# Mixed attention, Laplacian and expert kernel on one core: a new order of the work of all engines, with two output groups of PSUM banks exchanged

## The chip, the cores and the metric

The kernel runs on one core of a Trainium2 chip (trn2). The metric is the device time of one execution in microseconds (us), lower is better. Three timed runs of the kernel before gave 1138.33 us in the median (1136.92 to 1138.8).

## The reference

All data are fp32. For each of B = 8 batches `x` is 512 x 512 (512 time steps by 512 channels).

- Conditioning: `h = (x.T @ w[subject])` for the batch, a 512 x 512 x 512 product.
- Attention (RWKV style): `h` is mixed with its neighbour in time, with one weight vector for each of V, K, R and G, and each mixture is multiplied with a 512 x 512 matrix. With 16 heads of 32 channels, `y = (R K' * decay) V + R @ state`, where the state is carried from chunk to chunk. `y` is normalized by head, scaled, multiplied with `gelu(G)` and projected with Wo. `x1 = x + that`.
- Laplacian: `du = zX * lap_x(x1) + zY * lap_y(x1) + zR * x1 * (1 - x1)`, with reflected borders.
- Experts: top-1 router with 8 experts and a capacity of 512 tokens each over the `du` rows; `out = x1 + gate * (relu(du W1 + b1) W2 + b2)`.

## The kernel before, in words

Every engine has its own program, written out by hand, and semaphores tie them together (`s_...`, one wait each). `attention_bodies` (L342) calls `body(b)` of each engine for b = 0, 1, a hardware loop for b = 2 to 6, then 7, 8 and 9. In body b the projections and the attention of batch b run, the output product of batch b - 1 (its tail end), and the router work of batch b - 2. After the bodies the expert stage runs.

PSUM has eight banks of 128 x 512 fp32, `LOW[0..3]` and `HIGH[0..3]`.

- **TensorE, body (L650).** `project` (L472) multiplies in fp32r, each product as three (`split_product`, L458: high x high, high x low, low x high), 48 matmuls for a projection. V goes to HIGH, K and R to LOW, then `output_product(b - 1)` (L494, Wo) to LOW, which waits until ScalarE has copied R out of LOW, then G to HIGH. Then `du_transpose(b - 2)` (L510), 16 transposes of the Laplacian, and `logits` (L531), four groups of four products with 8 columns, which need the transposes copied to SBUF by ScalarE. Three of these groups stand ahead of `scores(b, 0)`, one behind it.
- **The chunks.** Four chunks c of 128 time steps: `scores` (L555; 16 products with 32 x 128 weights, head group i to bank HIGH[i]), `k_transpose`, `from_scores(c - 1)` (L621; 16 products with 128 x 32 weights), `cond_tile` (L464; the conditioning of batch b + 1, 4 fp32 products of 512 columns), `variance(c - 1)` (L636), `state_product` (L593) and `from_state` (L611; each four full 128 x 128 products, of which only the four diagonal 32 x 32 blocks are wanted). In the last chunk `cond_tile` comes first, and `from_scores(3)` closes the batch right behind `from_state(3)`.
- **The state.** VectorE masks the 128 x 512 product with `blk` (`state_step`, L1268), POOL multiplies the old state with its decay (`state_decay`, L1492), and VectorE adds the two. `st_new` and `st_old` share memory with the two buffers `mixed`.
- **ScalarE and VectorE** make the 16 mixed tiles of a batch (4 for each projection): `h_scaled` (L825, ScalarE), `mixed_tile` (L1124, VectorE), `mix_high` (L838, ScalarE), `mixed_low` (L1132, VectorE). A ring of four tiles feeds the projections, and the buffer `xw` of the conditioning lies in the same memory, so the loads of batch b + 1 (L380, L381) wait for the G projection to have used each tile (`used_wait`, L305).
- **Normalization**: `squares` (L1022), `variance`, `deviation` (L1032), `divide` (L1295), `affine` (L1043), POOL's `z_product` (L1498), `z_high` (L1039), `z_low` (L1289). The tails of chunks 2 and 3 run in the next body. In chunk c = 2 ScalarE does `affine(b, 0)` ahead of `squares(b, 1)` (L1003 to L1006).
- **Laplacian and router**: `laplacian` (L1145, VectorE) with `lap_factor` (L888, ScalarE) and `vertical` (L1466, POOL) for four row tiles in LAP_ORDER; in bodies 2 to 7 they stand in the tile pairs 10 to 14, behind the K projection. The router (L1177) has part 0 ahead of the first masks and part 1 in chunk 0. POOL's `scatter` (L1516) writes the rows with four indirect DMAs ahead of `state_decay(1)`.
- **SyncE (L405)** loads `x1h` for batch b - 1 when the Laplacian of b - 2 is finished, then `xw`, then stores and copies the halo rows.

## Time and profile before

| | |
|---|---|
| timed runs | 1138.33 us median, 1136.92 to 1138.8 |
| the profiled execution, its time | 1136.9 us |
| its span from first to last instruction | 1135.1 us |
| mean granted TensorE clock | 0.931 of full |
| PE busy | 1007.9 us (89%) |
| DVE, ACT, POOL busy | 695.9, 549.2, 260.0 us |
| start of the V projection of b = 1, 2, 3, 4, 5, 6, 7 | 117.1, 208.4, 313.1, 419.4, 525.5, 630.0, 732.9 us |
| first expert work of PE | 917.7 us |

PE is TensorE's matmuls, DVE is VectorE, ACT is ScalarE, POOL is GpSimd, SP is SyncE. A row of the timeline reads: start, duration, engine, line, operation, output <- inputs, shape, count, and in brackets how long the engine had been idle and who released it. fp32 matmuls appear as two records each (so four products are x8), and one fp32r matmul is one record.

### The profile page before, as it was taken

The page shows a single profiled execution, that of the slowest core. Times are in us where ns is not written, and L with a number is a line of the kernel's source. Part 1 is how long each engine was busy: PE and PEld are TensorE (multiplying, and loading weights), DVE is VectorE, ACT ScalarE, POOL GpSimd, SP SyncE. Part 2 cuts the span into 40 slices and gives each one's busy share as a digit, 9 for nine tenths or more (in the row PEclk, how much of TensorE's full clock was granted, in tenths as well). Part 3 has the DMA queues.
Part 4 walks back from the last instruction along what each step waited for, and adds up shares of the span by engine and source line. Part 5 has one row for each costly group of instructions (what it writes and reads, how often), then busy time and mean ns, then how long its engine had stood idle before and what let it go on. Part 6 is the DMA issues. An engine that isn't in the chain of part 4 may idle for free.

```text
span 1135.1 us, 16842 instructions
## 1 busy us (share of the span) xinstructions
PE 1007.9 (89%) x6080; PEld 771.3 (68%) x6080; DVE 695.9 (61%) x1180; ACT 549.2 (48%) x934; POOL 260.0 (23%) x182
## 2 busy tenths in 40 slices
PE   5899999999999999999999999999748369999992
PEld 2676786777577758766785777587636358877882
DVE  2765644674767666666757675757786625575541
ACT  3764844862483357427733852584252324443430
POOL 0004111120311131132113210412332503333432
PEclk9899999998999899989989999999767579999997
DMA  8019103004100400320050004001206174748642
GB/s 269 8 61 385 40 24 108 1 1 167 39 0 24 151 28 0 106 97 0 0 166 37 0 0 166 38 0 61 71 16 225 56 260 84 222 94 246 127 63 37
DMA packets 38971, 98.77 MB, mean 87 GB/s; under 512 B 5922, under 2 KB 6178, under 8 KB 34834
## 3 DMA queue, kind: packets, MB, share of 16 engines
q1 hardware_dynamic: 30066, 70.82, 18.1%
q0 software_dynamic: 8864, 27.40, 9.7%
q8 instruction: 26, 0.43, 0.2%
q14 instruction: 15, 0.12, 0.0%
HBM read 58.23 MB, written 35.78 MB: 83 GB/s over the span
## 4 chain that ended last, share of the span: by engine, by line
PE 54%; DVE 13%; ACT 11%; issue 11%; DMA 5%; POOL 3%; SPq 1%; ACTq 0%; DVEq 0%; POOLq 0%
PE bank L460 12%; PE bank L462 11%; PE bank L461 11%; PE bank L469 6%; PE bank L541 3%; DMA w_raw<-in_w 3%; DVE mix_lo L1135 2%; PE bank L572 2%; ACT yc L1048 2%; PE bank L597 2%; PE bank L631 2%; POOL slots L1522 2%; PE bank L639 2%; DVE att L1257 1%; ACT kr L884 1%
## 5 line engine op out<-in xcount | busy, mean ns | idle before, releaser
L460 PE MATMUL bank<-mix_hi,p_hi 128*128 128x512 f32 x384 | 150.6, 392 | 2.7 <-issue 2.0
L462 PE MATMUL bank<-mix_hi,p_lo 128*128 128x512 f32 x384 | 150.2, 391 | 0.0
L461 PE MATMUL bank<-mix_lo,p_hi 128*128 128x512 f32 x384 | 150.2, 391 | 0.0
L469 PE MATMUL bank<-xw 128*128 128x512 f32 x224 | 110.0, 636 | 0.4 <-DMA xw<-in_wcond 0.4
L1502 POOL TENSOR_TENSOR zt<-yc,zt 128x512 f32<-128x512 f32 x32 | 50.1, 1567 | 252.5 <-ACT yc L1048 252.5
L1135 DVE TENSOR_TENSOR mix_lo<-kdec,mix_hi 128x512 fp32r<-128x512 f32 x64 | 64.5, 1007 | 67.4 <-ACT mix_hi L845 66.6
L1572 POOL DMA_INDIRECT out_rows<-res,tok_i x32 | 67.0, 2092 | 148.6 <-DVE res L1438 141.3
L1257 DVE TENSOR_TENSOR att<-bank,decay 128x512 f32<-128x512 f32 x128 | 81.3, 681 | 24.9 <-PE bank L572 15.2
L460 PEld LDWEIGHTS bank<-mix_hi,p_hi 128*128 128x128 f32 x384 | 72.5, 189 | 19.7 <-issue 4.7
L462 PEld LDWEIGHTS bank<-mix_hi,p_lo 128*128 128x128 f32 x384 | 72.5, 189 | 15.4
L461 PEld LDWEIGHTS bank<-mix_lo,p_hi 128*128 128x128 f32 x384 | 72.4, 188 | 14.9
L469 PEld LDWEIGHTS bank<-xw 128*128 128x128 f32 x224 | 43.7, 206 | 48.4 <-issue 46.8
L1048 ACT ACTIVATE yc<-yc,lnwb 128x128 f32<-128x128 f32 x128 | 52.5, 486 | 39.6 <-DVE yc L1297 39.6
L460 PE MATMUL bank<-wo_hi,z_hi 128*128 128x512 f32 x128 | 51.9, 406 | 19.2 <-ACT kr L884 10.1
L1479 POOL TENSOR_TENSOR att<-x1h 128x512 f32<-128x512 f32 x28 | 44.9, 1613 | 102.8 <-DVE du L1162 76.7
L1129 DVE SCALAR_TENSOR_TENSOR kdec<-hs,maa_sb,kdec 128x512 f32<-128x512 f32 x64 | 47.8, 747 | 33.5 <-ACT kdec L835 33.4
L1129 DVE SCALAR_TENSOR_TENSOR st_old<-hs,maa_sb,st_old 128x512 f32<-128x512 f32 x64 | 65.3, 1020 | 1.0
L460 PE MATMUL bank<-p_hi,mix_hi 128*128 128x512 f32 x128 | 57.5, 449 | 7.4 <-DVE mix_lo L1135 7.4
L1490 POOL TENSOR_TENSOR rdec<-kr,rpow 128x512 f32<-128x512 f32 x24 | 31.6, 1342 | 140.7 <-PE bank L541 116.4
L835 ACT ACTIVATE kdec<-hs,maa_not 128x512 f32<-128x512 f32 x64 | 46.2, 722 | 30.3 <-DVE mix_lo L1135 21.3
L880 ACT ACTIVATE zt<-bank 128x512 f32<-128x512 f32 x32 | 19.1, 598 | 73.5 <-PE bank L462 71.5
L460 PE MATMUL bank<-xt_hi,w_hi 128*128 128x512 f32 x128 | 50.7, 396 | 3.3 <-DVE xt_lo L1422 3.3
(171 smaller groups left out, 2281.7 us busy)
## 6 DMA issues: line engine op xcount, KB each, us to landing
w_raw<-in_w SPq DMA_DIRECT2D x16, 1024.0 KB, 14.9
slots<-du POOLq DMA_DIRECT2D x8, 1032.0 KB
rows_sb<-slots SPq DMA_DIRECT2D x8, 1032.0 KB, 4.8
xw<-in_x SPq DMA_DIRECT2D x32, 256.0 KB, 5.1
xw<-in_wcond SPq DMA_DIRECT2D x32, 256.0 KB, 5.7
x1h<-in_x SPq DMA_DIRECT2D x8, 1024.0 KB, 4.8
out_rows<-x1h SPq DMA_DIRECT2D x8, 1024.0 KB, 7.2
x1h<-x1h SPq DMA_DIRECT2D x16, 224.0 KB, 5.6
```

The source lines that it names most:

```text
L460: pe.matmul(dst, lhs_hi, rhs_hi, start=start, stop=False)
L461: pe.matmul(dst, lhs_hi, rhs_lo, start=False, stop=False)
L462: return pe.matmul(dst, lhs_lo, rhs_hi, start=False, stop=stop)
L469: last = pe.matmul(dst[:], xw[:, 0, r, m * P:(m + 1) * P], xw[:, 1, r, :], start=r == 0, stop=r == KT - 1)
L835: act.activation(mixed[t % 2][:], hs[:, tt, 1:T + 1], ACT.Copy, scale=maa_not[:, p, tt:tt + 1]).then_inc(s_scaled, 1)
L1048: act.activation(y, y, ACT.Identity, bias=lnwb[:, 1, g:g + 1], scale=lnwb[:, 0, g:g + 1]).then_inc(s_aff, 1)
L1129: dve.scalar_tensor_tensor(m, hs[:, tt, 0:T], maa_sb[:, p, tt:tt + 1], m, ALU.mult, ALU.add).then_inc(s_mixed, 1)
L1135: dve.tensor_tensor(mix_lo[:, t % RING, :], mixed[t % 2][:], mix_hi[:, t % RING, :].bitcast(F32), ALU.subtract).then_inc(s_mix, 1)
L1257: dve.tensor_tensor(att[:, i, :], HIGH[i][:], decay[:, i, :, :].rearrange("p h q -> p (h q)"), ALU.mult).then_inc(s_mask, 1)
L1479: pool.tensor_tensor(lv_of(b)[:, n % 2, :], x1h[:, r, :], x1h[:, r + 2, :], ALU.add).then_inc(s_lv, 1)
L1502: pool.tensor_tensor(z_chunk(zt, c), yc[:, c % 2, :].rearrange("p (g q r) -> p g r q", g=KT, r=KT), z_chunk(zt, c), ALU.mult).then_inc(s_z, 1)
L1572: pool.indirect_dma_start(out, bass.IndirectOffsetOnAxis(tok_i[:, e, r:r + 1], 0), res[:, e, r, :], None, compute_op=ALU.add).then_inc(s_a ...
```

## The change

- **State in 32 columns.** `state` has [P, 2, KT, 32] instead of [P, 2, KT, 128], and only the diagonal blocks are computed: `state_product` is 16 products with 128 x 32 weights and 32 columns, and `from_state` 16 products with 32 x 32 weights (row group i, column group i, all into one bank). `state_step` does a copy or an add of 128 columns, and the decay of 128 columns, on VectorE; POOL's `state_decay` is gone, and so are `blk`'s mask and the sharing with `mixed`.
- **Banks.** Wo goes to HIGH, G to LOW. Wo needs the copies of V out of HIGH, G those of R out of LOW. `residual` reads HIGH.
- **TensorE order.** `du_transpose(b, k)` and `logits(b, k)` stand between the products of the G projection. `cond_tile(b + 1, 3)` moves behind `from_state(3)`, with `variance(b, 2)` behind it and ahead of `from_scores(3)`; `variance(b, 3)` alone stands in the V projection.
- **Laplacian.** `laplacian(b - 2, 0)` opens body b on VectorE, (1) follows tile pair 4, (2) and (3) come behind pair 10; the factors of ScalarE and the vertical sums of POOL come forward as well. For b - 2 = 6 no tile stands ahead of the chunks of body 7 any more: tile c follows chunk c. In body 8 the transposes and logits of batch 6 come ahead of Wo, and the scatter of batch 6 ahead of POOL's sums for batch 7.
- **ScalarE and VectorE order** are written anew; in the chunks ScalarE does `squares(b, 1)` ahead of `affine(b, 0)`.

```diff
@@ memory
-        state = sb_a("state", [P, 2, KT, P])
-        st_new = kdec
-        st_old = sb_a("st_old", [P, D])
-        mixed = (kdec, st_old)
+        state = sb_a("state", [P, 2, KT, N])
+        st_decayed = sb_a("st_decayed", [P, KT, N])
+        mixed = (sb_a("mixed_even", [P, T]), sb_a("mixed_odd", [P, T]))
@@ tensor
+        def transpose_bank(b, k):
+            return LOW[k] if is_last(b) else LOW[2 + k % 2] if is_before_last(b) else HIGH[k % 2]
+        def logit_bank(b):
+            return HIGH[0] if is_last(b) else HIGH[3] if is_before_last(b) else HIGH[2]
...
-                    last = pe.matmul(LOW[2][:, g * P:(g + 1) * P], kdec[:, g * P:(g + 1) * P],
-                                     v_sb[:, c, g * P:(g + 1) * P], start=True, stop=True)
+                    for i in range(G):
+                        h0 = g * P + i * N
+                        last = pe.matmul(LOW[2][i * N:(i + 1) * N, g * N:(g + 1) * N], kdec[:, h0:h0 + N],
+                                         v_sb[:, c, h0:h0 + N], start=True, stop=True)
...
-                    last = pe.matmul(LOW[c % 2][:, g * P:(g + 1) * P], state[:, c % 2, g, :], rdec[:, c % 2, g, :],
-                                     start=g == 0, stop=False, skip_group_check=True)
+                    for i in range(G):
+                        hp = slice(i * N, (i + 1) * N)
+                        last = pe.matmul(LOW[c % 2][hp, g * P:(g + 1) * P], state[hp, c % 2, g, :],
+                                         rdec[hp, c % 2, g, :], start=g == 0, stop=False, skip_group_check=True)
...
+                    def between_g(tt, m):
+                        if (b - 2).exists():
+                            if (tt, m) in ((0, 1), (0, 3), (1, 2), (2, 0)):
+                                du_transpose(b - 2, ((0, 1), (0, 3), (1, 2), (2, 0)).index((tt, m)))
+                            if (tt, m) in ((1, 1), (1, 3), (2, 2), (3, 0)):
+                                logits(b - 2, ((1, 1), (1, 3), (2, 2), (3, 0)).index((tt, m)))
...
-                    project(b, PG_, HIGH, free_g)
-                if b.exists() and (b - 2).exists():
-                    du_transpose(b - 2)
+                    project(b, PG_, LOW, free_g, between_g)
...
+                scores(b, KT - 1)
+                state_ready(b, KT - 1)
+                from_scores(b, KT - 2)
+                from_state(b, KT - 1)
+                if (b + 1).exists():
+                    cond_bank(b, KT - 1)
+                    cond_tile(b + 1, KT - 1, LOW[3])
+                variance(b, KT - 2)
                 from_scores(b, KT - 1)
@@ scalar, body(b), start
+                if lap:
+                    lap_factor(b - 2, 0)
+                    lap_factor(b - 2, 1)
+                if before:
+                    deviation(b - 1, KT - 2)
+                if now:
+                    h_scaled(b, 4)
+                    h_scaled(b, 5)
+                if before:
+                    z_high(b - 1, 0)
+                    deviation(b - 1, KT - 1)
+                if now:
+                    mix_high(b, 4)
+                    mix_high(b, 5)
+                if before:
+                    affine(b - 1, KT - 2)
+                    z_high(b - 1, 1)
...
+                    mix_high(b, 6)
+                    mix_high(b, 7)
+                    proj_evac(b, PV_, HIGH)
+                if before:
+                    affine(b - 1, KT - 1)
...
+                    h_scaled(b, 8)
+                    h_scaled(b, 9)
@@ vector, body(b)
+                if lap:
...
+                    laplacian(b - 2, 0)
+                if before:
+                    divide(b - 1, KT - 2)
+                    z_low(b - 1, 0)
+                if now:
+                    mix(b, 4)
+                if before:
+                    divide(b - 1, KT - 1)
...
+                if lap:
+                    laplacian(b - 2, 1)
+                if now:
+                    mix(b, 6)
...
-                dve.tensor_tensor(new.rearrange("p (g q) -> p g q", g=KT), LOW[2][:].rearrange("p (g q) -> p g q", g=KT),
-                                  blk.unsqueeze(1).to_broadcast([P, KT, P]), ALU.mult).then_inc(s_st, 1)
+                    dve.tensor_tensor(now, kv, st_decayed[:], ALU.add).then_inc(s_st, 1)
+                if c < 2:
+                    dve.wait_ge(s_st, b.at(5, 2 * c + 1))
+                    dve.tensor_tensor(st_decayed[:], now, wpow[:].unsqueeze(2).to_broadcast([P, KT, N]),
+                                      ALU.mult).then_inc(s_st, 1)
@@ gpsimd
-            def state_decay(b, c):
-                pool.wait_ge(s_st, b.at(5, 2 * c - 1))
```

## Rows read from the trace of the kernel before

**Rows 1.** Windows: length, busy PE, PEld, DVE, ACT, POOL; then PEclk, DMA, GB/s.

```profile
117.10:208.40 91.30, 90.22 (x597) 67.12 (x596) 48.88 (x69) 51.09 (x91) 12.80 (x9) 1.00 0.13 42
...
419.40:525.50 106.10, 100.95 (x649) 75.62 (x648) 69.15 (x120) 55.36 (x100) 22.29 (x17) 0.95 0.15 54
...
791.60:841.00 49.40, 35.98 (x377) 28.21 (x375) 38.86 (x76) 19.32 (x36) 18.15 (x15) 0.78 0.15 55
```

**Rows 2.** Timeline of PE, b = 4: the first matmul of the output product.

```profile
455.86 0.48 PE L460 MATMUL bank<-wo_hi,z_hi 128*128 128x512 f32 x1 [1.73 <-ACT kr L884]
```

**Rows 3.** Timeline of PE, b = 4: from the transposes to chunk 1.

```profile
478.04 1.91 PE L519 MATMUL bank<-cst,du 128*128 128x128 f32 x16
480.80 2.86 PE L541 MATMUL bank<-rw_sb,rdec 128*128 128x8 f32 x24 [0.85 <-ACT rdec L906]
...
487.53 5.44 PE L469 MATMUL bank<-xw 128*128 128x512 f32 x8
...
493.17 1.14 PE L597 MATMUL bank<-v_sb,kdec 128*128 128x128 f32 x8
494.24 1.17 PE L572 MATMUL bank<-kr 32*128 32x128 f32 x32
...
496.94 3.27 PE L469 MATMUL bank<-xw 128*128 128x512 f32 x7
```

**Rows 4.** Windows: the stretch 486 to 490 us.

```profile
486.00:490.00 4.00, 4.00 (x11) 2.54 (x12) 2.99 (x7) 0.23 (x1) 2.54 (x2) 0.50 0.17 61
```

**Rows 5.** Timeline of PE, b = 4, chunk 2.

```profile
511.74 2.08 PE L639 MATMUL bank<-sq,cst 128*128 128x512 f32 x2 [2.13 <-ACT yc L1030]
513.61 1.78 PE L597 MATMUL bank<-v_sb,kdec 128*128 128x128 f32 x8
```

**Rows 6.** Timeline of all engines in the same chunk.

```profile
505.62 1.05 POOL L1495 TENSOR_TENSOR st_old<-state,wpow 128x512 f32<-128x512 f32 x1
...
506.70 1.74 DVE L1281 TENSOR_TENSOR state<-kdec,st_old 128x512 f32<-128x512 f32 x1 [3.14 <-POOL st_old L1495]
...
509.08 1.65 ACT L1048 ACTIVATE yc<-yc,lnwb 128x128 f32<-128x128 f32 x4 [6.19 <-DVE yc L1297]
```

**Rows 7.** Timeline of PE, end of the last chunk of b = 3.

```profile
416.72 0.87 PE L631 MATMUL bank<-att,v_sb 128*32 128x128 f32 x4
...
418.38 1.06 PE L631 MATMUL bank<-att,v_sb 128*32 128x128 f32 x26 [0.19 <-DVE att L1257]
```

**Rows 8.** Groups of PE instructions by line over the span.

```profile
L631 PE MATMUL bank<-att,v_sb 128*32 128x128 f32 x1024 | 43.5, 277 | 3.1 <-DVE att L1257 2.7
...
L597 PE MATMUL bank<-v_sb,kdec 128*128 128x128 f32 x192 | 29.5, 303 | 3.9 <-DVE kdec L1265 3.9
L617 PE MATMUL bank<-rdec,state 128*128 128x128 f32 x192 | 27.2, 287 | 0.0
```

**Rows 9.** Timeline of PE, b = 1: end of the G projection, first conditioning tile.

```profile
173.46 0.39 PE L462 MATMUL bank<-mix_hi,p_lo 128*128 128x512 f32 x1
...
179.29 1.13 PE L469 MATMUL bank<-xw 128*128 128x512 f32 x2 [0.44 <-DMA xw<-in_wcond]
```

**Rows 10.** Timeline of DVE, b = 4: the low part of tile 8 (R's first).

```profile
439.36 1.63 DVE L1135 TENSOR_TENSOR mix_lo<-kdec,mix_hi 128x512 fp32r<-128x512 f32 x1 [0.94 <-ACT mix_hi L845]
```

**Rows 11.** Timeline of DVE, b = 4: first and last of a Laplacian's five instructions.

```profile
451.13 0.68 DVE L1154 TENSOR_TENSOR rdec<-x1h 128x510 f32<-128x510 f32 x1
...
453.53 0.75 DVE L1162 SCALAR_TENSOR_TENSOR du<-att,zs 128x512 f32<-128x512 f32 x1 [0.16 <-DVE att L1159]
```

**Rows 12.** Timeline of POOL, body 7: first scatter, then the vertical sum behind it.

```profile
815.73 1.00 POOL L1522 DMA_INDIRECT slots<-du,slot_i  x1 [10.45 <-DVE du L1251]
...
822.78 1.26 POOL L1479 TENSOR_TENSOR hs<-x1h 128x512 f32<-128x512 f32 x1
```

**Rows 13.** Timeline of PE, tail: output product and logits of batch 7.

```profile
849.79 0.76 PE L460 MATMUL bank<-wo_hi,z_hi 128*128 128x512 f32 x1 [9.13 <-DVE z_lo L1292]
...
880.98 6.99 PE L541 MATMUL bank<-rw_sb,rdec 128*128 128x8 f32 x32 [0.46 <-DVE base L1218]
```

More of the change, by code:

```diff
@@ L558, in scores @@
                     pe.wait_ge(s_pev, b.at(16, 12))
-                    if (b - 2).exists():
-                        for n in range(KT - 1):
-                            logits(b - 2, n)
                 for g in range(KT):
@@ L921, in body @@
                 if before:
+                    deviation(b - 1, KT - 2)
[10 more added lines that the diff above has]
+                    affine(b - 1, KT - 2)
                     z_high(b - 1, 1)
-                if now and not before:
+                elif now:
                     p_high(PR_)
+                if is_last(b - 1):
+                    du_evac(b - 2)
                 if now:
@@ L941, in body @@
                     h_scaled(b, 11)
-                if now:
-                    proj_evac(b, PK_, LOW)
-                if before:
-                    affine(b - 1, KT - 1)
+                if lap:
+                    lap_factor(b - 2, 2)
                 if now:
                     mix_high(b, 10)
+                    proj_evac(b, PK_, LOW)
                     mix_high(b, 11)
-                    h_scaled(b, 12)
-                    h_scaled(b, 13)
-                if now and not before:
-                    p_high(4)
                 if before:
@@ L955, in body @@
                     z_high(b - 1, 3)
+                elif now:
+                    p_high(4)
                 if lap:
-                    lap_factor(b - 2, 2)
+                    lap_factor(b - 2, 3)
                 if now:
-                    proj_evac(b, PR_, LOW)
+                    h_scaled(b, 12)
+                    h_scaled(b, 13)
                     mix_high(b, 12)
@@ L1163, in laplacian, with residual @@
                                          ALU.add).then_inc(s_lap, 1)
-            def residual(b):
+            def residual(b, tiles):
                 dve.wait_ge(s_resid, b.at(16, 16))
-                for r in range(KT):
+                for r in tiles:
                     dve.wait_ge(s_o, b.at(4, r + 1))
-                    dve.tensor_tensor(x1h[:, r + 1, :], LOW[r][:], x1h[:, r + 1, :], ALU.add).then_inc(s_x1, 1)
+                    dve.tensor_tensor(x1h[:, r + 1, :], HIGH[r][:], x1h[:, r + 1, :], ALU.add).then_inc(s_x1, 1)
             def bc_e(v):
@@ L1297, in divide, with mix @@
                 dve.tensor_tensor(yc[:, c % 2, :], yc[:, c % 2, :], sq[:, c % 2, :], ALU.mult).then_inc(s_nrm, 1)
+            def mix(b, t):
+                mixed_tile(b, t)
+                mixed_tile(b, t + 1)
+                mixed_low(b, t)
+                mixed_low(b, t + 1)
             def body(b):
                 now, before, last = b.exists(), (b - 1).exists(), (b - 2).exists()
-                if last and not is_last(b - 2):
+                lap = last and now
+                if lap:
@@ L1331, in body @@
-                if now and not before:
-                    tables(1)
-                if before:
-                    residual(b - 1)
+                    laplacian(b - 2, 0)
[6 more added lines that the diff above has]
+                    divide(b - 1, KT - 1)
+                elif now:
+                    p_low(PR_)
+                if lap:
+                    laplacian(b - 2, 1)
@@ L1335, in body @@
+                if lap:
+                    laplacian(b - 2, 2)
+                    laplacian(b - 2, 3)
+                if now:
+                    mix(b, 12)
+                    if not before:
+                        tables(0)
+                    mix(b, 14)
+                    if not before:
+                        tables(1)
+                if before and now:
+                    residual(b - 1, range(KT))
+                if lap:
+                    router(b - 2, 0)
                 if is_before_last(b - 1):
@@ L1337, in body @@
                     dve.memset(du_alt[:, :, META_TOKEN + 1:EW], 0.0).then_inc(s_init, 1)
+                if is_last(b - 1):
+                    router(b - 2, 1)
+                    residual(b - 1, range(3))
                     laplacian(b - 1, 0)
-                    laplacian(b - 1, 1)
-                if is_last(b - 1):
-                    for n in range(KT):
+                    residual(b - 1, (3,))
+                    for n in range(1, KT):
                         laplacian(b - 1, n)
-                    router(b - 2, 0)
-                    router(b - 2, 1)
-                if last and now:
-                    router(b - 2, 0)
                 if is_last(b - 2):
```

380 lines of the change are left out of this document (171 added, 209 removed).

## The prediction

> **What bounds the kernel now.** I read the page's busy shares first: TensorE is busy for 1007.9 of 1135.1 us, VectorE for 695.9, so only TensorE's idle time and its slow time can be won, and another engine matters where it is the one waited for. Windows over single batches come next [rows 1]: batch 4 takes 106.1 us (the starts in the table give 104.7, 106.3, 106.1, 104.5 and 102.9 for the five loop batches), TensorE is idle in 5 us of it, and its granted clock is 0.95, where batch 1, which has no transposes and logits, has 1.00. The timeline of TensorE then shows where these microseconds lie, and the waits name who is late. There are four places in each loop batch.
>
> (1) The output product starts after 1.73 us of idleness, released by ScalarE's copy of R out of the LOW banks [rows 2]. (2) From the transposes at 478.04 to the first state product at 493.17 pass 15.1 us. TensorE waits 0.85 us for ScalarE's copy of the transposes, and the conditioning tile takes 5.44 us where the next one has 7 of its 8 records in 3.27 us [rows 3]. [...] What came before was 16 transposes, the wait, and products of 8 columns. (3) In chunk 2 the variance waits 2.13 us for `yc`, and it and the state product then take 2.08 and 1.78 us [rows 5]. The chain behind this wait crosses four engines [rows 6]: POOL's scatter stands ahead of its state decay (505.62), VectorE waits 3.14 us for that decay, then divides, ScalarE waits 6.19 us for the division, runs four affine steps, and only then squares chunk 1. (4) In the last chunk `from_scores(3)` starts at 416.72 and its last part at 418.38, paced by VectorE's masks [rows 7].
>
> **The change part by part.** All figures are against the profiled execution (1136.9 us; the median of the runs is 1.4 us above it, which I leave out).
>
> *Output product into HIGH.* HIGH was emptied of V two projections earlier, so the 1.7 us go. The G projection in LOW needs R's copy only 11 us later, behind the output product, so nothing takes their place.
>
> *Transposes and logits between G's products.* Their work stays: 1.9 us of transposes, and at 2.86 us for three groups some 3.8 us for four. The wait of 0.85 us goes, since ScalarE has two or three us of G's products for each copy. The clock has no reason to fall either, as the projections on both sides run at full clock. The stretch of 15.1 us then becomes 1.9 + 3.8 + 1.2 (scores) + 0.7 (four transposes of K, an estimate from 16 in 1.9, with room) + 3.7 (8/7 of 3.27) + 0.3 (prefix) = 11.6 us [rows 3]. Gain 3.5 us.
>
> *Chunk 2.* The decay leaves POOL and is a step of 128 columns on VectorE, so the scatter no longer delays the state, and squares(1) no longer stands behind affine(0). The wait of 2.1 us goes. The half clock followed in two of the five batches; there it cost about 1.0 + 0.65 us (2.08 against about 1.05, 1.78 against 1.14 [rows 3, 5]), on average 0.7. Gain 2.8 us.
>
> *Last chunk.* Conditioning tile and variance (4.7 us) now lie between scores(3) and from_scores(3), longer than four masks (2.5 us). Gain 418.38 - 416.72 = 1.7 us, in all batches that have a next one [rows 7].
>
> *State products.* The old ones cost 29.5/24 = 1.2 us and 27.2/24 = 1.1 us a call; `from_scores`, also 32 records with 32-column weights but 128 columns moved, costs 43.5/32 = 1.4 us, 1.06 at full clock [rows 7, 8]. The new state product moves a quarter of its columns: between 0.3 us and 1.1 us, so from -0.8 to 0 us a call. The new `from_state` is nearest to `from_scores`: 1.1 us, no change, and its upper bound is a rival below. I take 0 for both. VectorE saves about 2 us a batch in shorter instructions, which the tiles below use up.
>
> Sum of the gains in a loop batch: 1.7 + 3.5 + 2.8 + 1.7 = 9.7 us.
>
> *What is late next: the mixed tiles.* In batch 4 the low part of R's first tile starts at 439.36 and, with POOL on the same memory, ends at 441.0; R starts near 443, slack 2.0 us [rows 10]. Now ScalarE has affine(3) (1.65 us [rows 6]) ahead of that tile. Tiles 2 and 3 start about 1.8 us later, because the last conditioning tile they need has moved toward the batch's end. V is 0.9 us shorter, as one variance left it. That makes 1.65 + 1.8 + 0.9 - 2.0 = 2.4 us of waiting somewhere in V to R. Two Laplacians of 3.1 us each (451.13 to 454.28 [rows 11]) now stand ahead of these tiles on VectorE as well; I count them as hidden in VectorE's waits for ScalarE. Uncovered, one adds up to 3.1 us. Bounds 0 and 5.5, taken 2.5.
>
> *The loads of xw.* The last load may be issued only when G has used its tile. In b = 1, where nothing stood between G and the chunks, it landed 5.5 us after G's end (173.8 to 179.29 [rows 9]). In the loop batches 9.5 us of transposes, logits and scores covered this; now only scores, K's transposes and three quarters of a tile do, 4.6 us. New wait 0.9, taken 1.0 us; bounds 0.4 and 2. SyncE's order is unchanged, and the load of `x1h`, released by the last Laplacian, comes earlier, away from the xw loads.
>
> Net for a loop batch: 9.7 - 3.5 = 6.2 us, five times 31 us. Batches 0 and 1 gain only the last chunk's 1.7 us each, less 1 us of late tiles: 2.4 us.
>
> *Body 7 and the tail.* The chunks of body 7 take 49.4 us [rows 1] with no conditioning tiles, so VectorE sets the pace: 38.9 us busy. Its order changes: the two Laplacians that ran beside the logits now stand behind chunks 0 and 1. POOL's vertical sum stands behind the scatter: 815.73 to 824.04 is 8.3 us, 6.0 without the decay and the decayed R between them [rows 12]. A Laplacian has 2.2 us to do meanwhile, so VectorE waits some 4 to 5 us. Against that the 3.2 us wait for POOL's decay and its contention go, and the logits before the chunks are shorter. I make it -4 us. Then the output product of batch 7 waits for the transposes, logits and prefix of batch 6: it starts about 19 us after the last chunk instead of 12.6 (837.2 to 849.79), but 9 us of that work no longer follow it. The last logits (880.98 [rows 13]) come out 1 us later. Net -3 us; bounds -12 and +8.
>
> Sum: 31 + 2.4 + 3 = 36.4 us; 1136.9 - 36.4 = 1100.5, forecast **1100 us**.
>
> **The rivals.**
>
> *A: the front of the batch becomes the bound* (12%). ScalarE has some 21 us of work in the 23 us from V's start to R's, and each pair of tiles needs three exchanges between ScalarE and VectorE. If each pair loses 1.5 us more over six pairs, the gain of a loop batch is eaten: 1128 to 1140 us. For it: VectorE and ScalarE wait for each other there already [rows 10]. Against it: 69 of 106 us of VectorE [rows 1].
>
> *B: none of the new waits appears* (18%). Tiles in time, xw in time, cheaper state products, a tail at its good bound: 17 + 9 us more, with some of the 19 us of the state products (24 calls by 0.8): 1060 to 1075 us.
>
> *C: slower, by the 32 x 32 tiles* (6%). `from_state` sends four row groups into one bank, where `scores` gives each its own. If its 16 products run one after another, each as long as one of the four full products (1.1/4 = 0.27 us), a call costs 4.2 us, 3.2 more, in the chain from state to state: 24 x 3.2 = 76 us, 1100 + 76 = 1177 us. It decides from 36/24 = 1.5 us more a call. Against it: `from_scores` writes four quadrants of one bank and overlaps fully [rows 7], and here too each product has a quadrant of its own.
> [...]
>
> *D: the half clock stays* (8%). If the clock falls in the chunks whatever precedes them, 2.8 of the 3.5 us stay: 1100 + 14 = 1114 us. Against it: batch 1, without transposes and logits, ran its chunks at full clock [rows 1].
>
> **How the numbers follow.** The forecast's own case has 56%. A measurement of this kernel can tell about 0.2% (2.3 us) from no change. Faster: forecast, B, D and a third of A, 86%; the same: a third of A, 4%; slower: C and the rest of A, 10%. The range takes the forecast with the late tiles at 0 to 5.5 us (-12 to +15), xw (-3 to +5) and the tail (-9 to +11), not all at once, D, and the edges of A and B: 1073 to 1126 us.
>
> **What would show it.** Per loop batch a span near 98 to 100 us; no wait ahead of the output product; a clock of 1.00 from the G projection to chunk 1, and a first conditioning tile of 3.7 us with a DMA wait of about 1 us; a variance in chunk 2 without a wait; `from_scores(3)` in about 1.1 us; waits of TensorE on `mix_lo`, 2 to 3 us a batch, at K's third tile and R's first; `from_state` near 1.1 us a call. A `from_state` near 4 us, or mix_lo waits above 8 us a batch, would make the forecast wrong, and so would a tail over 10 us off.

## The result, and the profile after

The kernel after takes **1159.24 us** in the median (1157.8 to 1162.82, four runs), the kernel before, on the same chip, 1138.57. The ratio is **1.018, 95% interval 1.015 to 1.021: slower by 1.8%**. The forecast was 1100, its range 1073 to 1126. The profiled execution spans 1157.8 us, 22.7 more than before, though TensorE is busy for less (994.9 us against 1007.9).

Windows over batch 4 by stage show where the time is. Of before: V; K and R with the wait for Wo; Wo; G to the batch's end.

```profile
419.40:432.20 12.80, 12.80 (x54) 9.88 (x54) 8.18 (x11) 10.70 (x19) 3.00 (x2) 1.00 0.00 0
432.20:455.90 23.70, 21.97 (x98) 17.79 (x96) 16.64 (x23) 17.11 (x34) 4.63 (x3) 1.00 0.00 0
455.90:467.10 11.20, 11.20 (x48) 9.05 (x49) 9.88 (x16) 6.91 (x11) 1.91 (x2) 1.00 0.00 0
467.10:525.50 58.40, 54.98 (x453) 38.90 (x451) 34.44 (x73) 20.64 (x38) 12.75 (x11) 0.91 0.27 99
```

Of after: V with the stop ahead of it; K and R; Wo; G to the batch's end.

```profile
418.60:436.40 17.80, 14.84 (x55) 11.58 (x52) 14.09 (x20) 13.21 (x24) 4.58 (x3) 0.81 0.01 3
436.40:466.80 30.40, 24.79 (x98) 19.65 (x97) 24.82 (x35) 18.67 (x34) 5.53 (x4) 0.89 0.08 27
466.80:477.90 11.10, 11.10 (x50) 9.01 (x49) 3.64 (x6) 2.74 (x6) 0.00 (x0) 1.00 0.05 21
477.90:526.90 49.00, 48.51 (x599) 33.29 (x597) 24.62 (x62) 21.10 (x37) 10.94 (x9) 1.00 0.29 98
```

From G on, the batch gained 9.4 us, and the clock went from 0.91 to 1.00. (The same stretch gained 5.9 to 9.4 us in the five loop batches, 7.9 in the mean; batch 4 is the best of them.) The front of the batch, where I had put 2.5 us of loss (and where the Wo wait was to give back 1.7), lost 5.0 us in V and 6.7 in K and R. So batch 4 is 2.2 us longer (108.3 against 106.1) where 6.2 less were forecast.

The timeline of TensorE, b = 4, answers to [rows 2, 3, 5, 7]: V's first two matmuls, R's, Wo's, the first group of transposes and of logits, the conditioning tile with its last two records, a state product, and `from_scores(3)`.

```profile
421.60 0.79 PE L467 MATMUL bank<-p_hi,mix_hi 128*128 128x512 f32 x1 [2.96 <-issue]
422.19 0.63 PE L468 MATMUL bank<-p_lo,mix_hi 128*128 128x512 f32 x1
...
453.35 0.77 PE L467 MATMUL bank<-mix_hi,p_hi 128*128 128x512 f32 x1 [5.47 <-ACT kr L910]
...
466.76 0.39 PE L467 MATMUL bank<-wo_hi,z_hi 128*128 128x512 f32 x1
...
479.21 0.60 PE L532 MATMUL bank<-cst,du 128*128 128x128 f32 x4
...
482.85 0.95 PE L560 MATMUL bank<-rw_sb,rdec 128*128 128x8 f32 x8
...
495.93 2.74 PE L476 MATMUL bank<-xw 128*128 128x512 f32 x6
499.14 1.13 PE L476 MATMUL bank<-xw 128*128 128x512 f32 x2 [0.47 <-DMA xw<-in_wcond]
...
500.55 0.46 PE L614 MATMUL bank<-v_sb,kdec 128*32 128x32 f32 x32
...
525.86 1.08 PE L651 MATMUL bank<-att,v_sb 128*32 128x128 f32 x32
```

Wo has no wait, transposes and logits have none either, and `from_scores(3)` is one piece of 1.08 us. But two waits are new: 2.96 us ahead of V, whose releaser is "issue" (nothing in the trace), and 5.47 us ahead of R, released by ScalarE's copy of K. Behind each, matmuls take 0.63 to 0.79 us where the same take 0.39 at a granted clock of 1.00 (for 5 to 6 us of V and of R). The granted clock there, from 421.60 to 427.30 and from 453.35 to 458.50, is 0.50, as in [rows 4]; this is meant by half clock. The windows above show a mean of 0.81 and 0.89.

The waits of TensorE, summed over the span (total, times, longest), say that it is a pattern:

```profile
PE bank L467 <- ACT kr L910: 36.7, 9, 5.5
...
PE bank L467 <- issue: 13.8, 6, 3.5
PE bank L467 <- DVE mix_lo L1160: 12.3, 6, 5.2
```

Why the copy is late is read from ScalarE's timeline (b = 5, where R starts at 560.61 after 5.49 us):

```profile
547.97 0.63 ACT L871 ACTIVATE mix_hi<-mixed_even 128x512 fp32r<-128x512 f32 x1 [3.94 <-DVE mixed_even L1154]
548.64 0.63 ACT L871 ACTIVATE mix_hi<-mixed_odd 128x512 fp32r<-128x512 f32 x1
549.18 2.04 ACT L910 ACTIVATE v_sb<-bank 128x512 f32<-128x512 f32 x4
551.09 1.65 ACT L1073 ACTIVATE yc<-yc,lnwb 128x128 f32<-128x128 f32 x4
552.63 0.73 ACT L861 ACTIVATE mixed_even<-hs,maa_not 128x512 f32<-128x512 f32 x1
...
558.67 0.80 ACT L925 ACTIVATE att<-x1h,zq 128x512 f32<-128x512 f32 x1
559.37 0.61 ACT L871 ACTIVATE mix_hi<-mixed_even 128x512 fp32r<-128x512 f32 x1
559.89 2.03 ACT L910 ACTIVATE kr<-bank 128x512 f32<-128x512 f32 x4
```

TensorE had finished K at 555.1 (560.61 - 5.49). Read it from the bottom: K's copy stands behind tiles 8 and 9, two scaled tiles, a Laplacian factor (L925) and `mix_high(10)`; tile 8 stands behind V's copy and affine(3); and all of it stands behind a wait of 3.94 us for mixed tile 6. VectorE's timeline names what that tile waits for: the Laplacian that was moved forward, two of its steps stretched to 1.53 and 1.66 us, where their medians over the span are 0.16 and 0.75, beside two operations of POOL (those two: 542.37 to 545.94).

```profile
542.07 0.68 DVE L1181 TENSOR_TENSOR rdec<-x1h 128x510 f32<-128x510 f32 x1
542.67 1.53 DVE L1182 TENSOR_SCALAR rdec<-x1h 128x2 f32<-128x2 f32 x1
...
544.83 1.66 DVE L1186 SCALAR_TENSOR_TENSOR att<-rdec,zs,att 128x512 f32<-128x512 f32 x1
546.53 0.75 DVE L1189 SCALAR_TENSOR_TENSOR du<-att,zs 128x512 f32<-128x512 f32 x1
547.19 0.75 DVE L1154 SCALAR_TENSOR_TENSOR mixed_even<-hs,maa_sb,mixed_even 128x512 f32<-128x512 f32 x1
```

For the stop ahead of V, the DMA view of the window 420 to 527 us has a queue (packets, MB, share) that the same window of before does not have at all:

```profile
q8 instruction: 8, 0.13, 0.6%
```

Windows from V's start to V's start give, before, 5 packets on this queue in b = 2 and none in b = 3 to 6; after, 8, 9, 9, 9 and 8 in the five. They also show what grew in TensorE's loop: 792 or 793 matmul records a batch where before had 649 or 650, because each full product of the state became four small ones (72 more matmuls a batch, two records each). So the fetches in every pass, the stop and the larger body come together. That the size of the body brings the other two was my guess at this point; e4 and e11 are about it. The price, 3.0 to 3.5 us at each of four back edges, is the trace's.

In body 7 the second state product waited for VectorE, which waited 5.29 us for POOL's vertical sum behind the scatter (timeline of TensorE):

```profile
832.73 0.66 PE L614 MATMUL bank<-v_sb,kdec 128*32 128x32 f32 x32 [7.41 <-DVE kdec L1290]
```

### The profile page after: what moved, and what is told of

It reads as the page before. It is cut to its first block, busy times and chain, and to the rows that moved or that the text cites. A ratio compares the mean times of both kernels' runs of the same rounds, so it can differ in the third digit from the quotient of the medians.

```text
span 1157.8 us, 19120 instructions
## 1 busy us (share of the span) xinstructions
PE 994.9 (86%) x7232; PEld 750.4 (65%) x7232; DVE 675.8 (58%) x1180; ACT 550.7 (48%) x934; POOL 249.6 (22%) x166
## 3 DMA queue, kind: packets, MB, share of 16 engines
q8 instruction: 66, 1.08, 0.4%
## 4 chain that ended last, share of the span: by engine, by line
PE 58%; DVE 13%; ACT 10%; issue 8%; DMA 7%; POOL 2%; SPq 1%; ACTq 0%; DVEq 0%; POOLq 0%
PE bank L467 13%; PE bank L469 12%; PE bank L468 12%; PE bank L476 7%; PE bank L560 3%; DMA w_raw<-in_w 3%; DMA xw<-in_wcond 3%; PE bank L651 2%; PE bank L592 2%; PE bank L637 2%; ACT mix_hi L871 2%; DVE mixed_even L1154 2%; DVE mixed_odd L1154 2%; DVE mix_lo L1160 2%; PE bank L659 1%
## 5 line engine op out<-in xcount | busy, mean ns | idle before, releaser
L467 PE MATMUL bank<-mix_hi,p_hi 128*128 128x512 f32 x384 | 162.1, 422 | 44.7 <-ACT kr L910 36.7
L468 PE MATMUL bank<-mix_lo,p_hi 128*128 128x512 f32 x384 | 155.4, 405 | 0.0
L476 PE MATMUL bank<-xw 128*128 128x512 f32 x224 | 104.8, 605 | 4.8 <-DMA xw<-in_wcond 4.8
L871 ACT ACTIVATE mix_hi<-mixed_even 128x512 fp32r<-128x512 f32 x64 | 40.2, 629 | 84.1 <-DVE mixed_even L1154 78.2
L467 PE MATMUL bank<-p_hi,mix_hi 128*128 128x512 f32 x128 | 57.2, 447 | 18.5 <-issue 12.9
L1154 DVE SCALAR_TENSOR_TENSOR mixed_even<-hs,maa_sb,mixed_even 128x512 f32<-128x512 f32 x64 | 58.3, 911 | 23.7 <-ACT mixed_even L861 22.7
L934 ACT ACTIVATE rdec<-bank 128x512 f32<-128x512 f32 x32 | 18.9, 596 | 111.5 <-PE bank L532 100.1
L1160 DVE TENSOR_TENSOR mix_lo<-mixed_odd,mix_hi 128x512 fp32r<-128x512 f32 x64 | 44.9, 702 | 30.9 <-ACT mix_hi L871 29.9
L1160 DVE TENSOR_TENSOR mix_lo<-mixed_even,mix_hi 128x512 fp32r<-128x512 f32 x64 | 44.2, 690 | 29.7 <-ACT mix_hi L871 27.4
L1154 DVE SCALAR_TENSOR_TENSOR mixed_odd<-hs,maa_sb,mixed_odd 128x512 f32<-128x512 f32 x64 | 60.0, 938 | 0.4
L1551 POOL DMA_INDIRECT slots<-du,slot_i x28 | 35.9, 1283 | 99.6 <-DVE du L1278 93.2
```

Of the source, the lines that this page charges most:

```text
L467: pe.matmul(dst, lhs_hi, rhs_hi, start=start, stop=False)
L468: pe.matmul(dst, lhs_hi, rhs_lo, start=False, stop=False)
L476: last = pe.matmul(dst[:], xw[:, 0, r, m * P:(m + 1) * P], xw[:, 1, r, :], start=r == 0, stop=r == KT - 1)
L871: act.activation(mix_hi[:, t % RING, :], mixed[t % 2][:], ACT.Copy).then_inc(s_mhi, 1)
L1154: dve.scalar_tensor_tensor(m, hs[:, tt, 0:T], maa_sb[:, p, tt:tt + 1], m, ALU.mult, ALU.add).then_inc(s_mixed, 1)
L1160: dve.tensor_tensor(mix_lo[:, t % RING, :], mixed[t % 2][:], mix_hi[:, t % RING, :].bitcast(F32), ALU.subtract).then_inc(s_mix, 1)
```

## The experiments

Two theories at first. **1:** the queues of ScalarE and VectorE set when R may start. **2:** the stops at the loop's edge do. All ratios are to the kernel before, on the same chip. The kernels ran on several chips, on which the kernel before took 1138.0 to 1139.3 us in the median, so a difference of a few microseconds between two rows of the table is known to a microsecond or two only. The recorded expectations call R's projection the residual projection.

| kernel | us | ratio, 95% interval |
|---|---|---|
| after | 1159.2 | 1.018 [1.015, 1.021] |
| e1: after, TensorE's loop written out | 1154.1 | 1.015 [1.010, 1.020] |
| e2: after, K's copy earlier | 1139.7 | 1.002 [0.999, 1.004] |
| e8: after, second Laplacian step back | 1135.6 | 0.9985 [0.997, 1.000] |
| e5: after, vertical sums ahead of the scatter in body 7 | 1156.0 | 1.015 [1.012, 1.017] |
| e3: e2 and tiles 8, 9 ahead of V's copy and affine(3) | 1129.1 | 0.991 [0.988, 0.994] |
| e3b: e3, loop written out | 1125.0 | 0.987 [0.985, 0.990] |
| e10: e2 and e8 together | 1115.6 | 0.978 [0.975, 0.980] |
| e9: e3, e5, e8 and a finer ScalarE order | 1109.6 | 0.974 [0.971, 0.976] |
| e6: e9, loop written out | **1098.8** | **0.966 [0.963, 0.969]** |
| e7: before, loop written out | 1141.3 | 1.001 [0.999, 1.004] |
| e4: before, 320 wait instructions more per batch | 1156.9 | 1.018 [1.012, 1.024] |
| e11: before, 160 of them | 1155.4 | 1.014 [1.011, 1.017] |

**e1, the loop written out.**

```diff
-            attention_bodies(pe, body)
+            for b in range(B + 2):
+                body(Step(0, b))
```

> The kernel after, with TensorE's program alone written out batch by batch instead of as a hardware loop; the other engines and all arithmetic unchanged. Theory 1 (the queues of ScalarE and VectorE set when the residual projection can start, through K's copy out of the low banks): the 3.0 to 3.5 us stops ahead of V's projection in batches 3 to 6 vanish, but the wait ahead of the residual projection grows from 5.5 to about 8.5 us, so at most 4 us in all are won (1155 to 1159). Theory 2 (the stops at the loop's edge, with the half clock behind them, are on the path themselves): four stops of 3.2 us and 1.5 to 3 us of half clock for each vanish from the time, about 1140 to 1143. Both: no stop named issue ahead of V, and no burst of instruction fetches on the DMA queue at each edge of the loop.

1154.1 us, 5.1 less. The stops are gone, and the waits behind them have grown in their place:

```profile
PE bank L467 <- ACT kr L911: 39.2, 9, 5.5
...
PE bank L467 <- DVE mix_lo L1161: 23.2, 7, 7.0
...
PE bank L467 <- issue: 4.0, 7, 0.7
```

Against after, `issue` is 9.8 us less, `mix_lo` 10.9 more, `kr` 2.5 more. Theory 1 holds in the kernel after: TensorE comes to V sooner and waits longer. It had put the new wait ahead of R, at 8.5 us; that wait stayed at 5.5, and the new one, 2.7 us, is inside K, for a mixed tile. The gain was 1 us over its bound of 4, far from theory 2's 16 to 19.

**e2, K's copy earlier.**

```diff
                     mix_high(b, 9)
+                    proj_evac(b, PK_, LOW)
                     h_scaled(b, 10)
...
                     mix_high(b, 10)
-                    proj_evac(b, PK_, LOW)
```

> The kernel after, with ScalarE's copy of K out of the low banks moved from behind the high half of mixed tile 10 to right behind that of tile 9, ahead of two scaled h tiles, a Laplacian factor and that mixed half. Theory 1: K's last column is there about 5 us before its copy, and 2.5 to 2.7 us of work come out of that gap, so the wait ahead of the residual projection falls from 5.5 to about 2.9 us in batches 3 to 6, and by as much elsewhere: about 15 us less, 1143 to 1147. Mixed tiles 10 and 11 come up to 1.5 us later and should still be in time. Theory 2: no change within 2 us.

1139.7 us, 19.6 less for one line moved. R's wait is halved, as expected (b = 5, 5.49 before the move):

```profile
546.06 0.77 PE L467 MATMUL bank<-mix_hi,p_hi 128*128 128x512 f32 x1 [2.77 <-ACT kr L910]
```

Six times 2.6 would be 15.6; I had left out that some half clock behind the wait goes too (R of b = 2: 11.17 us instead of 13.77, of b = 6: 11.14 instead of 12.81; in b = 3 to 5 and 7 R still takes 12.6 to 12.8).

**e3, tiles 8 and 9 ahead of V's copy and affine(3).** Based on e2.

```diff
                     mix_high(b, 7)
-                    proj_evac(b, PV_, HIGH)
-                if before:
-                    affine(b - 1, KT - 1)
-                elif now:
+                if now and not before:
                     p_high(PG_)
                 if now:
                     h_scaled(b, 8)
...
                     mix_high(b, 9)
+                    proj_evac(b, PV_, HIGH)
                     proj_evac(b, PK_, LOW)
+                if before:
+                    affine(b - 1, KT - 1)
+                if now:
                     h_scaled(b, 10)
```

> As the kernel with K's copy moved, and also scaled tiles 8 and 9 with the high halves of their mixed tiles moved ahead of V's copy and of the affine step of the batch before. Theory 1: tile 8 comes about 3.5 us sooner, the waits inside K for mixed tiles vanish, and the wait ahead of the residual projection is 0 to 1.5 us; with the half clock behind that wait gone too it is 5 to 6 us less in each of six batches, 30 to 36 us, 1123 to 1129. Theory 2 (the stop at the loop's edge alone): no change within 4 us. If V's copy, now later, holds K back (K follows V in other banks, so I don't expect it), a wait appears between V and K.

1129.1 us, 30.1 less than after. In b = 3 to 6 no wait for K's copy is left. The next one shows: mixed tile 10, ready 1.66 us late in the middle of R.

```profile
446.48 0.50 PE L467 MATMUL bank<-mix_hi,p_hi 128*128 128x512 f32 x1 [1.66 <-DVE mix_lo L1161]
```

**e8, the second Laplacian step back, nothing else.**

```diff
-                if lap:
-                    laplacian(b - 2, 1)
                 if now:
                     mix(b, 6)
...
                     mix(b, 10)
+                if lap:
+                    laplacian(b - 2, 1)
```

> The kernel after, with nothing changed but VectorE's second Laplacian step, put back from ahead of mixed tiles 6 and 7 to behind 10 and 11. Theory 1 in its VectorE form: the 3.9 us that ScalarE waits for tile 6 go, everything behind it on ScalarE, K's copy too, comes 3.5 to 4 us sooner, the residual projection's wait falls from 5.5 to about 2 us in batches 3 to 6: 18 to 24 us less, 1135 to 1141. Theory 1 in its ScalarE form (the copies and the affine step ahead of tile 8 are the bound, and the Laplacian only fills a wait): under 4 us less.

1135.6 us, 23.7 less: the VectorE form, at the good end of its 18 to 24. R's wait in b = 4:

```profile
440.64 0.61 PE L467 MATMUL bank<-mix_hi,p_hi 128*128 128x512 f32 x1 [2.50 <-ACT kr L910]
```

So one step of 5.1 us on VectorE, ahead of a tile that starts a chain of ScalarE and VectorE, costs 3.9 us a loop batch in the mean (the five take 514.9 us together instead of 534.4; the rest of the gain comes later). In b = 3 to 6 the wait ahead of R falls by 2.3 to 3.0 us (5.47 to 2.50 here); in b = 2 it grows by 0.6, where waits in K go instead (`mix_lo` falls from 12.3 to 6.2 us over the span). How much of the step's price is its length and how much POOL's work beside it, this run does not tell.

**e10, the two moves together.**

The edits of e2 and e8 on the kernel after.

> The kernel after with only two moves: VectorE's second Laplacian step behind mixed tile 11, and K's copy behind the high half of tile 9. TensorE's loop stays. The first alone left waits of 2.5 to 3.2 us ahead of the residual projection, the second takes 2.6 us of work from ahead of the copy: no wait there, and the half clock behind it gone too: 13 to 20 us less than 1135.6, 1116 to 1122. If the two gains overlap (both shorten the same wait, and the next one, for mixed tile 10, is close behind): 1126 to 1131.

1115.6 us, 43.6 less than after, as much as the two alone (19.6 and 23.7) together. In b = 3 to 6 R has no wait; in b = 2 and 7 it keeps 1.9 and 2.0 us. The window over batch 4 (V's start to V's start) is 99.1 us, and the mean of the five 99.6, where the prediction wanted 98 to 100:

```profile
406.30:505.40 99.10, 95.22 (x792) 70.83 (x792) 65.87 (x120) 55.66 (x100) 20.73 (x16) 0.98 0.17 60
```

**e5, the vertical sums ahead of the scatter in body 7.**

```diff
+                if is_last(b):
+                    vertical(b - 1, 0)
+                    vertical(b - 1, 1)
                 if lap:
                     scatter(b - 2)
-                if is_last(b):
-                    vertical(b - 1, 0)
-                    vertical(b - 1, 1)
```

> The kernel after, with GpSimd's first two vertical sums of the Laplacian of batch 6 put ahead of the scatter of batch 5 in the last batch, instead of behind it. Theory: the 7.4 us wait of the second chunk's state product comes from VectorE's Laplacian step ahead of k_decay, which waits for the vertical sum, which stands behind four scatters of 1.27 us each. It should fall to 2 us or less, and 5 to 6 us come off the time (1152 to 1154), if the chain between the chunks and the last transposes is not filled by something else. Rival: the last Laplacian work is needed anyway, so it only moves: within 1 us of after.

The wait fell as told, from 7.41 to 2.19 us, and the time by 3.3 us, less than the 5 to 6 expected (the intervals of the two kernels overlap, so its size is not settled). From V of b = 7 on the profiled execution is 3.4 us shorter (414.8 instead of 418.3), although the wait ahead of R in that body is 5.48 us in it instead of 3.99; the tail's transposes come 4.5 us sooner after V's start, so in this execution the work did not only move.

```profile
833.59 0.66 PE L614 MATMUL bank<-v_sb,kdec 128*32 128x32 f32 x32 [2.19 <-DVE kdec L1290]
```

**e3b, e3 with the loop written out** (the edits of e3 and e1).

> The kernel with scaled tiles 8 and 9 and K's copy moved forward on ScalarE, and TensorE's program written out instead of looped. Theory 1: with the residual projection's wait gone, TensorE no longer waits for ScalarE at that place, so the stops at the loop's edge are now on the path. Four stops of 3.1 us and 1.5 us of half clock behind three of them are 17 us; part of that comes back as a longer wait for mixed tile 10, which was already 1.7 us late and is not made sooner. Taking half: 8 to 10 us less than 1129, 1119 to 1121; with all of it 1112. If the stops stay hidden as in the looped kernel after: 1127 to 1130.

1125.0 us, 4.1 less than e3, under the 8 to 10 expected. Most of it came back: tile 6 is now 2.7 us late in each loop batch, and tile 10 still 1.3 to 1.7.

```profile
428.73 0.80 PE L467 MATMUL bank<-mix_hi,p_hi 128*128 128x512 f32 x1 [2.72 <-DVE mix_lo L1162]
```

Tile 6 stands behind the Laplacian step, which e3b leaves in place. This asked for e8 and for both together:

**e6, all of it.** e3b, e5, e8, and on ScalarE:

```diff
                     h_scaled(b, 7)
+                    proj_evac(b, PV_, HIGH)
                     mix_high(b, 6)
...
-                    proj_evac(b, PV_, HIGH)
                     proj_evac(b, PK_, LOW)
-                if before:
-                    affine(b - 1, KT - 1)
-                if now:
                     h_scaled(b, 10)
                     h_scaled(b, 11)
-                if lap:
-                    lap_factor(b - 2, 2)
-                if now:
                     mix_high(b, 10)
                     mix_high(b, 11)
+                if before:
+                    affine(b - 1, KT - 1)
+                if lap:
+                    lap_factor(b - 2, 2)
```

> All of it together and the Laplacian undone in part: the written-out TensorE program, GpSimd's vertical sums ahead of the scatter, V's copy in the time in which ScalarE waited ahead of mixed tile 6, K's copy behind tile 9, the affine step behind tile 11, and VectorE's second Laplacian step put back from ahead of tile 6 to behind tile 10. Theory 1: no wait ahead of the residual projection and none over 1 us for mixed tiles in batches 3 to 6; 5 batches at about 97 us (V 12.1, K and residual 22.0, Wo 11.3, gate with transposes and logits about 18, chunks about 33), 1096 to 1106. Rival: VectorE beside GpSimd is what holds the tiles (its operations last up to 2.4 times as long beside GpSimd's), then waits for tiles of 2 to 3 us stay and the time is 1110 to 1118.

**1098.8 us, 3.4% faster than the kernel before and some 5% faster than after.** The window over batch 5, V's start to V's start: 97.5 us, full clock, TensorE idle in 3.3 us of it.

```profile
495.60:593.10 97.50, 94.25 (x793) 69.52 (x793) 66.40 (x120) 56.49 (x100) 21.03 (x16) 1.00 0.18 60
```

**e9, e6 with the loop back.**

> The fastest kernel so far (1098.8), with TensorE's program looped again and nothing else changed. Where ScalarE and VectorE no longer set the start of the residual projection, the stops at the loop's edge should all be on the path: four of 3.1 us and 1.5 us of half clock behind three or four of them, 17 to 19 us more, 1114 to 1119. If most of it is hidden still (as it was in the kernel after, where writing out won 5 us of 19): 1102 to 1106.

1109.6 us, 10.8 more (9.0 by the ratios, as the two ran on different chips). Shown are the stop ahead of V of b = 5 and the window over b = 4. The time lies between the two expectations: a stop and the half clock behind it (7.3 to 8.7 us for V's first half, 5.7 without) make 4.7 us or more at three of the four edges and 3.1 at the last, but b = 2 to 5 are only 3.1, 4.2, 2.9 and 2.8 us longer than in e6, since waits around K, some 0.6 us each in e6, are swallowed and the half clock falls into the batch behind. Batch 6, which has no stop at its end, is 1.3 us shorter, and what lies outside the loop 1.3: together 10.4 us between the two profiled executions.

```profile
506.25 0.79 PE L467 MATMUL bank<-p_hi,mix_hi 128*128 128x512 f32 x1 [3.14 <-issue]
...
406.40:506.30 99.90, 95.41 (x793) 70.98 (x793) 66.31 (x120) 56.36 (x99) 21.05 (x16) 0.98 0.17 59
```

**e4, e11 and e7: is it the size of the loop?** They change the kernel before. e7 writes its loop out; e4 and e11 put satisfied waits (on a semaphore that has long had its value) ahead of each split product in the loop. A batch has 80 such products, so by the kernels' text the eight waits of e4 are 640 a batch and the four of e11 are 320. The table and the recorded expectations count them, and the loop as a whole, in the compiled programs, which have one instruction for two such waits: 320 and 160. It is a count of the programs; no trace shows it. The edit of e4:

```diff
+                for _ in range(8 if in_loop[0] else 0):
+                    pe.wait_ge(s_cst, n_cst)
```

> [...] Theory of the code's size: the loop no longer stays in the engine's instruction memory, so a stop of about 3 us named issue appears ahead of V's projection in each batch from 3 to 6, the instruction queue moves packets in every batch, and the time grows by 13 to 25 us. If the size has nothing to do with it: no stop ahead of V, no packets after the first passes, and the time within 3 us of before.

1156.9 us, 18 more. The stops came, but at every second edge (ahead of b = 3 and of b = 5) and longer. The instruction queue moves 7 packets from 315 to 425 us, none from 425 to 530, and 9 from 530 to 650. Fetches and stops are what the runs show; of an instruction memory in the engine, which the expectation speaks of, they show nothing. The two stops are 9.5 us, and V behind each takes 2.7 us more at half clock:

```profile
317.38 0.77 PE L464 MATMUL bank<-p_hi,mix_hi 128*128 128x512 f32 x1 [4.87 <-DVE mix_lo L1140]
...
427.97 0.47 PE L464 MATMUL bank<-p_hi,mix_hi 128*128 128x512 f32 x1 [0.15 <-issue]
...
539.01 0.77 PE L464 MATMUL bank<-p_hi,mix_hi 128*128 128x512 f32 x1 [4.66 <-DVE mix_lo L1140]
```

The name `mix_lo` in the brackets is no cause: the one that ended last, at 316.7, is a later tile's, and V's first tile was there at 308.5; the kernel before has the same tile at 316.7 to 317.4 and starts V at 313.1 without a stop.

> Half the dose of the kernel before with more instructions: four satisfied waits ahead of each split product in TensorE's loop, 160 in a batch instead of 320. It brackets where the loop stops fitting. By the compiled program the loop of before has 518 instructions, this one 678, the double dose 838, and the kernel after 590, but with 72 more matmuls, each of which is several instructions on the engine. If the loop still fits: within 3 us of before, no stop ahead of V. If not: 10 to 18 us more, with stops of 3 to 5 us at some or all edges.

Not settled. The profiled execution, 1145.7 us, has no stop ahead of V and the same 26 instruction packets as before; the three others, without a trace, took 1154.7 to 1160.0 us. The half dose at least does not force the stops. In the counts that its expectation gives, it has more instructions in the loop (678) than the kernel after (590), which fetches 8 or 9 packets in each pass; by this execution that count alone is not the measure. An estimate of mine that orders the four kernels rightly takes the trace's records of a batch, matmuls and weight loads, and adds the 160 or 320 waits: 1297 before and some 1460 in e11, without stops; 1586 after and some 1620 in e4, with them.

> Control: the kernel before with TensorE's program written out instead of looped. Its loop shows no stop named issue ahead of V's projection from batch 3 on, so there is nothing to win: within 3 us of before. A gain of 10 us or more would mean that writing out helps by something else than the stops, and would take the reading of the two other written-out kernels away.

1141.3 us, the same as before within its interval. V of b = 4 starts without a stop, and the instruction queue moves packets all the same (DMA view of the window 423 to 526 us):

```profile
421.91 0.50 PE L460 MATMUL bank<-p_hi,mix_hi 128*128 128x512 f32 x1
...
q8 instruction: 5, 0.08, 0.3%
```

The written-out kernels (e1, e3b, e6, e7) fetch 5 to 7 packets in every batch and do not stop at its edge. So these packets came without a stop; what the stopping kernels have besides is the jump back. Writing the loop out gains nothing where no stop was, so the 9 to 11 us of e6 against e9 are the stops'. The 5.1 and 4.1 us of the other two pairs point the same way, at the edge of what the intervals can tell.

## Why the prediction was wrong

**What was right.** Most of the gains in the loop batches. No wait ahead of Wo (1.7 us). Transposes and logits inside G, the first conditioning tile at full clock, no variance wait in chunk 2, `from_scores(3)` in 1.08 us: G to the batch's end gained 9.4 us in batch 4 and 7.9 in the mean, where these three terms, less 1.0 us for the xw loads, said 7.0. The xw wait was 4.8 us over seven batches, 0.7 each, taken 1.0. The state products, taken at no change, cost 11.2 us over the span instead of 29.5, some 0.47 us a call, so the truth lay near the lower bound; that is some 2.3 us a batch, so of the mean gain of 7.9 some 5.6 are left for the terms that said 7.0. `from_state` stayed at 1.1 us a call.

```profile
L637 PE MATMUL bank<-rdec,state 32*32 32x128 f32 x768 | 26.7, 277 | 0.0
...
L614 PE MATMUL bank<-v_sb,kdec 128*32 128x32 f32 x768 | 11.2, 200 | 8.0 <-DVE kdec L1290 8.0
```

That refutes rival C: 16 products with 32 x 32 weights into one bank take 26.7/24 = 1.11 us together, and their 32 records last 277 ns each in the mean, 8.9 us one after another, so they overlap. Each product has its own quadrant of the bank. Rival D is refuted by the clock of 1.00 from G on, in all five loop batches.

**The step that failed is "What is late next: the mixed tiles"**, taken at 2.5 us a batch with bounds 0 and 5.5. It cost some 8.4 us in K and R of batch 4 (30.4 us against 22.0 of work). Three things were wrong in it.

1. It looked only at when tiles come, not at what else was moved past them. ScalarE's copy of K frees the bank that R needs, and its new place behind `mix_high(10)`, where before it stood ahead of `affine(3)` and `mix_high(10)`, was visible in the full diff. Moving it back alone gives 19.6 us (e2). The sign of being wrong that the prediction gave, `mix_lo` waits above 8 us a batch, did not come (12.3 us over the whole span): the waits bear the name of K's copy, 36.7 us.
2. "I count them as hidden in VectorE's waits for ScalarE" was said of the two Laplacian steps, with a rough bound of 3.1 us beside it. The second was not hidden. It stands at the head of a chain in which the two engines wait for each other tile by tile, and beside POOL it takes 5.1 us, not 3.1 [rows 11]. Moving it back alone gives 23.7 us (e8).
3. The new wait has a follower. Behind the wait ahead of R, of 4.0 to 5.5 us in the five loop batches, the granted clock is 0.50 for the next 3 us or more in each of them. I had priced the half clock behind removed waits but not behind new ones; R takes 12.7 to 13.8 us instead of 11.

This is rival A's outcome (1128 to 1140, 12%), but its price was too small: it was given the slow exchange of the tiles, not the copy behind them, and 1159 lies outside it too. The two moves together give back 43.6 of the 59 us between forecast and result (e10).

**A step was missing: the size of TensorE's loop.** Nothing in the prediction asked what 72 more matmuls do to the pass from one turn of the loop to the next. In the kernel after the four stops come to 12.9 us, and the half clock behind three of them to some 6 (V's first half takes 7.3 to 8.6 us instead of 5.75). Only 5 of these 19 us are on the path there (e1), as ScalarE is late anyway, but once the other waits are gone it is 9 to 11 (e6 against e9). That more instructions alone can bring such stops is shown by e4, stops and packets where before had none; how large a body may be, and in what it is counted, was not settled (e11).

**Body 7 and the tail** were taken at -3 us with bounds -12 and +8, and came out at +16, outside the bounds. From V of batch 7 to the end of its chunks it is 114.8 us instead of 104.3. The front's waits are in there too (2.8 us for a tile, 4.0 for K's copy, and half clock behind it). The wait behind POOL was forecast at 4 to 5 us of VectorE and became 7.4 of TensorE; mending it took 5.2 us off the wait and 3.3 off the time (e5). The rest, 5.6 us behind the chunks, was not tried.

The sum by spans: up to V of batch 2 it is 3.3 us less than before (forecast 2.4 less), b = 2 to 6 9.9 more (31 less), the rest 16 more (3 less), together 22.6.

## What to carry to other kernels

When a step is moved on one engine, list for every queue what now stands ahead of what, and price first the copies that free a buffer: one line of ScalarE's order was worth 1.7% here. A long step goes behind a chain of small exchanges between two engines, not at its head: the 5.1 us there cost the engine that waits at the end 3.9. And when a change multiplies instructions inside a hardware loop, look at the queue of instruction fetches: here 8 or 9 packets in every pass of the loop went with stops of 3.0 to 3.5 us at its edge. A change that looks like a loss can hold a gain: here most of what was forecast for the loop batches was there, and two moves uncovered it (0.978).

## What was not expected of the hardware

- In the kernel after the instruction queue moves 8 or 9 packets, of some 16 KB each, in every pass of the loop, and TensorE stops for 3.0 to 3.5 us ahead of V at each of the four back edges; a batch has 792 or 793 matmul records. Before (649 or 650 records) has no packets in b = 3 to 6 and no stop, and e11, with the same records and 320 waits by its text, has none either in the one execution with a trace. In e4, with 640 waits, the queue moves 7 and 9 packets from 315 to 425 us and from 530 to 650, and none from 425 to 530 and from 650 to 752, and the stops are 4.7 to 4.9 us at two of the four edges. Why it alternates is open.
- 640 satisfied waits in a batch (e4) cost nothing between the stops: in b = 4 V to Wo takes 36.6 us with them and 36.5 without.
- In the kernel after (b = 5) a VectorE step beside POOL's took 1.66 us where its median is 0.75, and one of two columns 1.53 instead of 0.16, so this Laplacian lasts 5.1 us instead of the 3.1 of [rows 11].
